# Cross-attention and the feed-forward net of a decoder layer in one block, with the weight statistics taken earlier

**Trace summary.** How to read it: one execution, slowest core, us unless ns; L and a number is a source line. 1 busy time by engine, 2 the same in 40 slices (tenths; PEclk the granted TensorE clock), 3 DMA queues, 4 the chain that set the end, 5 groups by cost and what they waited for, 6 DMA issues and landing times. The chain is left out here.

```text
span 1910.2 us, 41905 instructions
## 1 busy us (share of the span) xinstructions
PE 1618.2 (85%) x11940; PEld 873.2 (46%) x12004; DVE 1588.6 (83%) x2107; ACT 1378.8 (72%) x2829; POOL 888.1 (46%) x1378
## 2 busy tenths in 40 slices
PE   6999999999994699999999999999157777777775
PEld 5777777777773233333333333333023333333332
DVE  5788778777884699999999999998459999999986
ACT  4555455554552288888888888887449999999996
POOL 4666766766763322323232323231654445554542
PEclk9999999999997699999999999997568888888887
DMA  4244344344343564444444444443333333333311
GB/s 138 79 121 125 103 123 122 104 125 117 109 120 111 108 191 117 115 116 110 117 114 115 111 117 114 116 110 136 98 94 96 107 100 106 108 99 99 100 66 45
DMA packets 118567, 211.03 MB, mean 110 GB/s; under 512 B 32097, under 2 KB 34689, under 8 KB 116737
## 3 DMA queue, kind: packets, MB, share of 16 engines
q1 hardware_dynamic: 110338, 209.51, 39.0%
q0 software_dynamic: 8192, 1.07, 0.3%
HBM read 133.41 MB, written 76.02 MB: 110 GB/s over the span
## 5 line engine op out<-in xcount | busy, mean ns | idle before, releaser
L901 DVE TENSOR_REDUCE b_smax<-b_m 128x2 f32<-128x1024 f32 x512 | 620.2, 1224 | 53.3 <-PE b_m L956 45.6
L876 ACT ACTIVATE b_prob<-b_e 128x512 f32<-128x512 f32 x1024 | 556.6, 599 | 100.0 <-PE b_e L1003 84.4
L1003 PE MATMUL b_e<-b_xs,b_cs 50*128 50x512 f32 x1024 | 329.9, 480 | 15.6 <-ACT b_prob L876 10.7
L986 PE MATMUL b_av<-b_prob,b_vT 128*32 128x256 f32 (+1 forms) x3584 | 319.0, 428 | 3.2 <-ACT b_prob L876 0.5
L956 PE MATMUL b_m<-b_cs,b_xs 48*128 48x512 f32 x1024 | 282.7, 439 | 37.4 <-POOL b_vT L805 31.3
L1768 PE MATMUL c_y_ps<-c_w,c_hqT 128*128 128x512 bf16 x481 | 171.1, 520 | 114.0 <-issue 106.5
L1003 PEld LDWEIGHTS b_e<-b_xs,b_cs 50*128 50x128 f32 x1024 | 131.0, 187 | 229.7 <-ACT b_prob L876 210.2
L827 POOL TENSOR_SCALAR b_max_part<-b_neg_max 16x128 fp32r<-16x128 f32 x64 | 18.4, 288 | 421.5 <-ACT b_neg_max L867 421.5
L357 ACT ACTIVATE a_prob<-a_bank,a_neg_max 128x128 f32<-128x128 f32 x512 | 182.1, 420 | 3.9 <-DVE a_neg_max L431 3.9
L1768 PEld LDWEIGHTS c_y_ps<-c_w,c_hqT 128*128 128x128 bf16 x512 | 62.7, 127 | 212.3 <-issue 186.3
L837 POOL DMA_DIRECT2D b_xs<-b_max_part x256 | 136.1, 537 | 43.4 <-POOL b_max_part L830 36.6
(11 more groups left out here) (146 smaller groups left out, 3214.8 us busy)
## 6 DMA issues: line engine op xcount, KB each, us to landing
scratch_c_part<-a_c_part SPq DMA_DIRECT2D x64, 256.0 KB
scratch_x_part<-a_x_part SPq DMA_DIRECT2D x64, 256.0 KB
b_xs<-scratch_x_part SPq DMA_DIRECT2D x128, 128.0 KB, 3.0
b_cs<-scratch_c_part SPq DMA_DIRECT2D x128, 128.0 KB, 3.0
scratch_heads<-b_heads SPq DMA_DIRECT2D x64, 256.0 KB, 2.4
a_xT<-in_xT SPq DMA_DIRECT2D x32, 256.0 KB, 5.8
a_c_in<-in_ctx SPq DMA_DIRECT2D x32, 256.0 KB, 2.6
a_x<-in_x SPq DMA_DIRECT2D x32, 256.0 KB, 4.1
```

The costliest lines, as they stand in the source:

```text
L876: act.activation(prob[k % 8][:, :], e_ps[bank_of(k)][:, :], ACT.Exp, scale=0.25).then_inc(exp_done, 1)
L901: dve.tensor_reduce(smax[g][:, :, j, qc], m_ps[u % 2][:, :, :], AX.X, ALU.max, negate=True).then_inc(max_done, 1)
L986: last = pe.matmul(av_ps[2 * XD * h:2 * XD * (h + 1), cols], vT[p][:, lc, XG * g + h, :], prob[(XG * n + 2 * j + e) % 8][:, cols], start=( ...
L1003: pe.matmul(e_ps[bank_of(2 * u + e)][:, :], cs[p][g][half(e), j, lc * P:(lc + 1) * P], xs[p][g][half(e), j, :], start=True, stop=True).the ...
```

**Starting point.**

| what | us |
|---|---|
| median of 3 executions | 1924.82 (1924.41 to 1925.77) |
| the profiled execution | 1911.97 |
| its span | 1910.2 |
| PE / DVE / ACT / POOL busy | 1618.2 / 1588.6 / 1378.8 / 888.1 |

**Computes.**

```python
x = layernorm(x + self_attention(x, Wq, Wk, Wv, Wo))        # 16 heads, causal, RoPE
x = layernorm(x + cross_attention(x, ctx, gamma))           # 8 heads over the feature axis
x = layernorm(x + ffn(x, w1, b1, ln_g, ln_b, w2, b2))       # 512 -> 2048 -> 512

def weight_quant(w):                                        # w1 and w2, one scale for a matrix
    scale = 1.0 / clip(mean(abs(w)), 1e-5)
    return clip(round(w * scale), -1, 1) / scale
def bitlinear158(x, w, b):
    return einsum('bsd,od->bso', act_quant(rms_norm(x)), weight_quant(w)) + b
def ffn(x):
    h = gelu(silu(bitlinear158(x, w1, b1)))
    return bitlinear158(layer_norm(h, ln_g, ln_b), w2, b2)
```

**Change tried.** Self-attention: its four weight stages become parts of one shared tensor `stage` (128 x 8192); as each is used up, a quarter of `w2T`, and after that a quarter of `w1T`, is loaded there, and ScalarE sums the magnitudes (8 activations of 128 x 2048, in its steps 3 to 10; its first 11 steps are written out and not looped). Cross-attention and feed-forward share one block, PSUM and semaphores. GpSimd works on the weights in "slots" between its stores of maxima, four slots to a pass: the mean by way of a DRAM row, then per quarter scale, clip and unshift (24 operations of 128 x 2048); `w2T` is loaded again in pass 7, the vectors in pass 9. The loops of SyncE and VectorE have those passes (7 and 9; 3) written out, GpSimd's loop is written out entirely. The last sequence's heads are stored within the first steps of the feed-forward pipeline. TensorE, before its first feed-forward work, waits for all readers of PSUM in cross-attention.

```diff
 # self_attention
+            def sum_ffn(t):
+                if 3 <= t < 2 * KC + 3:
+                    i = t - 3
+                    m, c = (1, i) if i < KC else (0, i - KC)
+                    act.wait_ge(ffn_ld, 16 * (i + 1))
+                    act.activation(magnitude[:, :], w_stage[:, c * F:(c + 1) * F], ACT.Abs,
+                                   accum_out=w_abs[:, m, c:c + 1]).then_inc(ffn_summed, 1)
...
 # cross_attention, GpSimd
             def step(s, p, first, last):
                 store_max(s, p, 1, first=first)
                 if not last:
                     values(*after(s, p), first=first)
+            weights.prepare(pool, 4 * s + 2 * p)
+            if not last:
                     store_max(*after(s, p), 0)
+                weights.prepare(pool, 4 * s + 2 * p + 1)
...
 # cross_attention, VectorE: the last step no longer sums the weights
-                    if last and n in (0, STEPS - 1):
-                        m = min(n, 1)
-                        dve.wait_ge(ffn_ld[m], 16 * KC)
-                        for c in range(KC):
-                            dve.tensor_reduce(ffn_abs[:, m, c:c + 1], ffn_stage[m][:, c * F:(c + 1) * F], AX.X,
-                                              ALU.add, apply_absolute_value=True).then_inc(ffn_sums, 1)
...
 # cross_attention, SyncE: the last stores, each after a step of the feed-forward pipeline
+        def rest(t):
+            if t == 0:
+                store_heads(NB - 2, 1)
+            if t == 1:
+                load_den(NB - 2)
+            if t == 2:
+                store_rden(NB - 2)
+                store_heads(NB - 1, 0)
+            if t == 3:
             store_heads(NB - 1, 1)
+            if t == 4:
             load_den(NB - 1)
+            if t == 6:
             store_rden(NB - 1)
...
 # feed_forward
+        def round(self, pool, m, c, work):
+            part = stage[:, c * F:(c + 1) * F]
+            dst = (w1 if m == 0 else w2)[:, :, :].rearrange("p a b -> p (a b)")
+            n = KC * m + c
+            if work == 0:
+                pool.wait_ge(w_scale_done, 1)
...
+                pool.tensor_scalar(part, part, w_scale[:, m:m + 1], ROUND, ALU.mult, ALU.add).then_inc(w_scaled, 1)
+            if work == 1:
+                pool.wait_ge(w_scaled, n + 1)
+                pool.tensor_scalar(part, part, ROUND - 1.0, ROUND + 1.0, ALU.max, ALU.min).then_inc(w_clipped, 1)
+            if work == 2:
+                pool.wait_ge(w_clipped, n + 1)
+                pool.tensor_scalar(dst[:, c * F:(c + 1) * F], part, 1.0, -ROUND, ALU.mult, ALU.add).then_inc(w_done, 1)
...
 # feed_forward, ScalarE
-            for c in range(KC):
-                scale(0, c)
-            def second_matrix(t):
-                if t == 0:
-                    for c in range(KC):
-                        scale(1, c)
-
-            pipeline(act, NB, 6, step, also=second_matrix)
+        act.wait_ge(w_done, 2 * KC)
+        pipeline(act, NB, 6, step)
...
 # feed_forward, TensorE
             pe.wait_ge(const_ld, 16 * CONSTS)
-            for m in range(2):
-                pe.wait_ge(w_red, 3 * m + 1)
-                pe.matmul(y_ps[:, m:m + 1], ones[:, :], w_sum[:, m:m + 1], start=True, stop=True).then_inc(w_tot, 1)
+        pe.wait_ge(sems["exp_done"], XH * KC * NB)
+        pe.wait_ge(sems["max_done"], XH * KC // 2 * NB)
+        pe.wait_ge(sems["neg_done"], 2 * NB)
+        pe.wait_ge(sems["heads_done"], 2 * NB)
```

More of the change, by code:

```diff
@@ L393, in step @@
                     q_transposed(t)
-            pipeline(act, NB, 2, step)
+            def sum_ffn(t):
[5 more added lines that the diff above has]
+                                   accum_out=w_abs[:, m, c:c + 1]).then_inc(ffn_summed, 1)
+            for t in range(2 * KC + 3):
+                step(t, lambda k: k <= t)
+                sum_ffn(t)
+            with act.Fori(2 * KC + 3, NB) as t:
+                step(t, lambda k: True)
+            for t in range(NB, NB + 2):
+                step(t, lambda k: t - k < NB)
         @block.vector
@@ L624, in bank_of @@
         return k % 3
[L626 to L693, removed]
-                    pair(s, False, False)
[L695 to L706, removed]
-                for e in range(2):
[L709 to L783, removed]
-                step(s, 0, first, False, not last, weights[0])
-                step(s, 1, False, last, not last, weights[1])
-            pairs(sp, pair)
-            store_heads(NB - 1, 1)
-            load_den(NB - 1)
-            store_rden(NB - 1)
-            for g in range(2):
-                sp.wait_ge(heads_st[g], 16 * NB)
-            sp.wait_ge(rden_st, 16 * NB)
-        @block.gpsimd
-        def _(pool):
-            n = 0
-            for c in (cs[0][0], cs[0][1], cs[1][0], cs[1][1]):
-                for e in range(2):
-                    pool.memset(c[HALF * e + 32:HALF * (e + 1), :, :].bitcast(F32), 1.0).then_inc(ones_done, 1)
-                    n += 1
-                    pool.wait_ge(ones_done, n)
-            for v in vT:
-                pool.memset(v[:, :, :, XD:2 * XD], 1.0).then_inc(ones_done, 1)
@@ new lines, in sb, with sem @@
+    def sb(name, shape, dt=F32):
+        return ctx.enter_context(nc.sbuf_tensor("b_" + name, shape, dt))
+    def sem(name):
+        return ctx.enter_context(nc.semaphore("b_" + name))
+    xs = [[sb(f"xs{p}{g}", [P, 2, D], F32R) for g in range(2)] for p in range(2)]
+    cs = [[sb(f"cs{p}{g}", [P, 2, D], F32R) for g in range(2)] for p in range(2)]
+    ident = sb("ident", [P, P])
+    cT_in = sb("cT_in", [P, KC, S])
+    vT = [sb(f"vT{p}", [P, KC, XH, 2 * XD]) for p in range(2)]
+    prob = [sb(f"prob{i}", [P, D]) for i in range(8)]
@@ new lines, in cross_attention @@
+    smax = [sb(f"smax{g}", [P, 2, 2, KC]) for g in range(2)]
+    neg_max = [sb(f"neg_max{g}", [XG * KC, P]) for g in range(2)]
+    max_part = [sb(f"max_part{g}", [XG * KC, PARTS, P], F32R) for g in range(2)]
+    heads = [sb(f"heads{g}", [P, D]) for g in range(2)]
+    den = sb("den", [P, XH * D // P])
+    rcp = sb("rcp", [P, XH * D // P])
+    gamma = sb("gamma", [P, 1])
+    rden = sb("rden", [P, XH * D // P])
+    m_all, e_ps, av_ps = psum
+    m_ps = [m_all[:, 2 * i:2 * i + 2, :] for i in range(2)]
@@ new lines, in cross_attention @@
+    const_ld = sem("const_ld")
+    ones_done = sem("ones_done")
+    stack_ld = [[sem(f"stack_ld{p}{g}") for g in range(2)] for p in range(2)]
+    cT_ld = sem("cT_ld")
+    vT_done = sem("vT_done")
+    score_done = [sem(f"score_done{e}") for e in range(2)]
+    exp_done = sems["exp_done"]
+    max_score = sem("max_score")
+    max_done = sems["max_done"]
+    mt_done = sem("mt_done")
+    neg_done = sems["neg_done"]
+    part_done = sem("part_done")
+    max_ld = [[sem(f"max_ld{p}{g}") for g in range(2)] for p in range(2)]
@@ new lines, in cross_attention, with after, before, pairs @@
+    av_done = sem("av_done")
+    heads_done = sems["heads_done"]
+    heads_st = sems["heads_st"]
+    den_ld = sem("den_ld")
+    rden_done = sems["rden_done"]
+    rden_st = sems["rden_st"]
+    pool_passed = sem("pool_passed")
+    STACK_LOADS = 2 * (len(X_BANDS) + len(C_BANDS))
+    MAX_LOADS = 2 * PARTS
+    def after(s, p):
+        return s + p, 1 - p
+    def before(s, p):
+        return (s + p - 1, 1 - p)
+    def pairs(eng, pair, apart=()):
+        pair(0, True, False)
+        at = 1
+        for a in (*apart, NB // 2 - 1):
+            if a > at:
+                with eng.Fori(at, a) as s:
+                    pair(s, False, False)
+            pair(a, False, a == NB // 2 - 1)
+            at = a + 1
@@ L1045, in feed_forward, with values @@
-def feed_forward(nc, NB, t_in, scratch, stage, w_abs, out):
+        for v in vT:
+            pool.memset(v[:, :, :, XD:2 * XD], 1.0).then_inc(ones_done, 1)
+            n += 1
+            pool.wait_ge(ones_done, n)
+        weights.constants(pool)
+        def values(s, p, first=False):
+            b = 2 * s + p
+            pool.wait_ge(cT_ld, 16 * b + 16)
+            if not first:
+                pool.wait_ge(av_done, STEPS * (b - 1))
+            pool.sem_inc(pool_passed, 1)
+            pool.tensor_scalar(vT[p][:, :, :, 0:XD], cT_in[:, :, :].rearrange("p c (h d) -> p c h d", h=XH),
+                               1.0, 0.0, ALU.mult, ALU.add).then_inc(vT_done, 1)
@@ new lines, in gpsimd, with step @@
+        values(0, 0, first=True)
+        store_max(0, 0, 0, first=True)
+        def step(s, p, first, last):
+            store_max(s, p, 1, first=first)
+            if not last:
+                values(*after(s, p), first=first)
+            weights.prepare(pool, 4 * s + 2 * p)
+            if not last:
+                store_max(*after(s, p), 0)
+                weights.prepare(pool, 4 * s + 2 * p + 1)
+        for s in range(NB // 2):
+            step(s, 0, s == 0, False)
+            step(s, 1, False, s == NB // 2 - 1)
@@ new lines, in scalar, with copy_heads, evict_max, step @@
+    def scalar(act):
```

(224 more changed lines are left out.)

1550 lines of the change are left out of this document (726 added, 824 removed).

**Predicted.** Where the change acts, the prediction saw no engine as the bound but a serial stretch from the last head copies to the first silu. 1924.8 - 56 + 2 + 3 gave about 1874 us, range 1862 to 1888.

**Effect.** The edit saved 2.5% of the run time.

The changed kernel takes 1871.47 us (median of 4, 1861.99 to 1878.47) where the kernel before took 1924.62 (median of 4, 1909.49 to 1925.77): a ratio of 0.9752, 95% interval 0.9707 to 0.9797, about 48 us less by the ratio. Its profiled execution took 1878.47 us with a span of 1876.7.

The account below looks back on a forecast made before the run.

Parts of the forecast that it names:

- The boundary, forecast 56 us: Between cross-attention and feed-forward: up products end near 1351.7, silu's table load starts there or shortly after, not at 1408.13; about 56 us less.
- The feed-forward stage, forecast unchanged: After the first silu: ScalarE and VectorE set the same feed-forward step as before, so the gain stays.
- Self-attention, forecast 2 us slower: Eight sums added on ScalarE, busy only 43.4 of 80 us, while TensorE is busy 77.4; 2 us expected.
- Cross-attention, forecast 3 us slower for loops and transfers: Weight operations fit GpSimd's gaps between maxima; 3 us added for loops cut open and transfers in the way.
- The way in which the change would have ended slower: In cross-attention, all 24 weight operations (61.4 us) delay the maxima's rows and TensorE: about 1935 us; chance of slower 0.03.

**Why the prediction was right, and where its terms were off.**

The main cause of the gain is the boundary between cross-attention and feed-forward. From the last copy of heads to the first silu the kernel before needs 67.6 us, the changed one 17.1: 50.5 us less. Weights that are ready give 22.7 us of that, norming the first sequences beside the last step, in the same block, 27.8. With the two blocks separated again and the weights still ready, that stretch took 44.9 us, and the kernel 1888.67 us, 21.5 longer than the changed kernel on the same chip (1867.12); GpSimd's long drain then no longer stands at the end, which gives 6.4 of the 27.8 us back.

The forecast was 1874 us, by -56 + 2 + 3; measured were 1871.47, 48 us less than before by the ratio. The direction and the mechanism were right, three terms were off in opposite ways, and one was missing.

- **The boundary, forecast 56 us, measured 50.5.** The forecast let TensorE make the undo-scale transpose of the first sequence (of the per-row scales that its bias is multiplied with) 0.6 us behind the last copy's end, finish that sequence's up products 8.5 us later and silu's table load begin there, 9.3 us behind the copy's end; it began 15.25 us behind it. The step that failed is that TensorE sets this pace. Its first transposes did come 0.25 us behind the copy, but the undo-scale transpose waited for GpSimd and came 2.9 us behind; the products ended 9.7 us later (15 of them took 5.92 us at a granted clock of 0.53, from 1359 to 1365 us, where they had taken 4.81 at 0.70); and silu waited another 2.7 us for a scale that GpSimd moves on when it is at its fourth sequence. That last wait stood in the trace of the kernel before, where the products ended at 1403.6 and GpSimd released the table load at 1408.13; the forecast left it out. GpSimd, with the loads that it waits for, takes 8.7 to 10.4 us for a sequence: 30.0 us from its first one to silu's table load in the changed kernel, 29.6 with separate blocks. It is free for the first only when it has sent the last maxima, 14.15 us before the last copy starts. In the trace before these were 21 us, because the last step was long (26.8 us, after the change 20.1): in the kernel before with the weight loads moved out of that step, it took 20.05 us and the 21 fell to 14.
- **The feed-forward stage, forecast unchanged:** it took 497.8 us in both traces.
- **Self-attention, forecast 2 us slower.** With that function alone put into the kernel before, the kernel took 1906.14 us, ratio 0.9963 (0.9941 to 0.9985), thus 7 us less. The sums did hide under TensorE, as argued; that the steps would be quicker was not seen.
- **Cross-attention, forecast 3 us slower for loops and transfers.** Two larger things hide in it. To form the mean, GpSimd stores each partition's sums to DRAM, 256 elements of 4 bytes, and loads them back. The step of a sequence that contains this trip takes 32.5 to 39.3 us in place of 21.2, since the stores hold up the other transfers and TensorE's clock falls at the wait: 11 to 18 us lost. Against that, the weight loads cost 9.3 and 16.3 us in two traces of the kernel before (first two and last two steps, over 21.2 us, or 20.05 for the last), and 3.0 and 6.2 in two of the changed kernel, which loads 4 MB there and not 8. That the loads make the last step slow is shown by the kernel before with all of them in the first pass: the last step fell to 20.05 us, the first two rose to 27.1 and 25.2, and the time stayed (1916.99 us against 1919.64).
- **The end, not in the sum:** GpSimd's drain at the end of the last block took 9.83 us and not 0.66, and the span ends 6.5 us later behind the last norm.

With the trip through DRAM left out the kernel took 1848.44 us, 18.7 less than the changed kernel on the same chip, with a step of 21.2 us and a drain of 2.63: the long step and the long drain are both that trip's. Added up as measured, -50.5 for the boundary, -7 for self-attention, +11 to 18 for the trip, -13 to -3 for the weight loads and +6.5 for the end, the terms give -53 to -36 us, around the measured -48. So the overestimate of the boundary and the trip's two losses were made up for by self-attention and by the weight loads that left cross-attention. That the total came within 3 us of the forecast is luck; a right total is no proof of its terms.

The way in which the change would have ended slower, every weight operation delaying the maxima, did not come about, although the operations took 87.6 us and not the forecast 61.4. The forecast had taken all 24 at 2.56 us, the unshift of the kernel before; clipping takes 7.07 us on GpSimd, more than its mean idle time of 6.6 us before the maxima, and yet steps with weight work keep to 21.2 us.

What stays open: why self-attention's steps are shorter; which part of the trip lengthens the drain; and why the clock stays low for 20.5 us in one trace and 37.5 in another.

**What to carry to other kernels.**

When an idle engine takes on work, its busy time matters less than what its transfers do to the others: 88 us of weight operations on GpSimd cost nothing to be seen here, and a kilobyte taken through DRAM 4 bytes at a time cost 18.7 us. Where a pipeline's fill is moved beside the stage ahead, look for the engine that turns over slowest per item (here GpSimd with its loads, 9 us for a sequence) and when it comes free; here that set the gain, not the engine that stood idle. Check the terms of a sum stage by stage against the trace, even if the total fits.

**What the runs showed of the hardware that was not expected.**

- Two stores of 128 elements of 4 bytes to DRAM took 8.6 us to land, and loads of 128 KB issued beside them 7.5 to 7.8 us, where 3.1 are usual (the kernel without the stores). The Trainium skill, "DMA: Bandwidth & Descriptors" (Specifications), says that a transfer under 512 B makes the engine read, modify and write; the trace agrees that such stores are slow (512 B took 8.6 us, where 4 KB of maxima from the same queue take 2.1 in the kernel without them), and adds that they slow the transfers of other queues too; the read-modify-write itself no run here shows.
- TensorE's granted clock fell to 0.50 at a wait of 5.5 us and stayed there for 37.5 us in one trace, with TensorE busy 34.09 of 38 us in that stretch; in two other traces it fell at waits of 3.8 and 4.7 us and stayed there for 20.5. So a wait of 4 to 6 us lengthened the step by 11 to 18.
- GpSimd's drain at the end of a block took 0.66 us (feed-forward alone) and 1.37 to 1.38 us (self-attention) where it had issued no DMA, 2.63 to 2.98 us where it had sent maxima, and 9.83 and 10.02 us where the trip of 4-byte elements had been among its transfers, more than 600 us earlier.
- Clipping 128 x 2048 floats (max, then min) takes 7.07 us on GpSimd, scaling them with an offset 1.97.
